# Attention and routed experts: weight parts out of the attention, two slot tiles per expert, gate logits on quarter columns, slot rows scaled on ScalarE

## The edit

ScalarE makes no high part and VectorE no low part inside the attention bodies; the high parts are then made as 12 in the routing, 9 while the rows are gathered, and 2 per expert tile. Every expert gets at least two slot tiles, so up to 28 tiles exist in the program (23 before), and the weights of expert e are waited for at tile 2e. The gate logits of a tile come from four products, each to its own 32 output partitions, a copy of these parts, and one product with a 0/1 matrix that sums them. ScalarE takes over the normalised rows of the last three tiles, the placing of the value and skip weights, and the scaling of the slot rows by the token number. The slot arithmetic rounds in float instead of shifting integers, and the order of work behind the last tile is changed.

```diff
+    LEAST = 2
+    SLOT_TILES = 2 * (C * B // P) + LEAST * (E - 2)
...
+        ACT_NORM2 = range(NT - 3, NT)
-        HI_START, HI_WAIT, HI_ROUTE, HI_EACH = 2, 2, 20, 2
-        HI_TILES = range(1, NT - 1)
-        LO_BODIES = range(2, NT - 1)
-        LO_EARLY, LO_EACH = 10, 3
+        HI_START, HI_ROUTE, HI_GATHER, HI_EACH = 2, 12, 9, 2
+        LO_EARLY, LO_FIRST, LO_EACH = 4, 3, 2
...
@@ scalar @@
-                if t == NT - 1:
-                    split_hi(HI_WAIT)
                 if t >= 1:
                     gate_copy(t - 1)
-                if t in HI_TILES:
-                    split_hi(1)
+                if t - 2 in ACT_NORM2:
+                    norm2(t - 2)
+            norm2(NT - 2)
             gate_copy(NT - 1)
+            parts_copy(NT - 2)
+            parts_copy(NT - 1)
+            norm2(NT - 1)
             split_hi(HI_ROUTE)
+            for t in range(NT):
+                act.wait_ge(hi_eq_done, 1)
+                act.activation(hi_token[:].rearrange("p (k t) s -> p t k s", k=TOPK)[:, t], hi_eq[:].rearrange("p (k t) s -> p t k s", k=TOPK)[:, t],
+                               ACT.Copy, scale=token_no[:, t:t + 1]).then_inc(hi_token_done, 1)
+            split_hi(HI_GATHER)
...
@@ vector @@
-            place_vs()
...
             for t in range(NT):
                 before, after = t >= 1, t + 1 < NT
+                if t >= 3:
+                    parts_copy(t - 3)
...
-                if t in LO_BODIES:
-                    split_lo(1)
                 if after:
                     normalise(t + 1)
-            decide(0)
+            parts_copy(NT - 3)
+            mark_late(0)
+            name_kind(0)
             residual(NT - 1)
             stats_2(NT - 1)
             mean_var2(NT - 1)
-            split_lo(1)
+            choose(0)
...
-            chain(v.tensor_copy(slot_i[:], slot_f[:]))
-            chain(v.tensor_scalar(hi_i[:], slot_i[:], 7, None, ALU.arith_shift_right))
+            chain(v.tensor_scalar(hi_up[:], slot_f[:], 1.0 / P, ROUND, ALU.mult, ALU.add))
...
-            for k in range(TOPK):
-                v.tensor_tensor(hi_token[:, k * NT:(k + 1) * NT, :], hi_eq[:, k * NT:(k + 1) * NT, :],
-                                token_no[:].rearrange("p (t a) -> p t a", a=1).to_broadcast([P, NT, ST]),
-                                ALU.mult).then_inc(hi_token_done, 1)
+            chain(v.tensor_scalar(hi_off[:], hi_up[:], -ROUND, float(-P), ALU.add, ALU.mult))
...
@@ tensor @@
-                    mm = pe.matmul(logits_of(t), resT[:, t % 2, c, :], w_centred[:, c, :], start=(c == 0), stop=(c == NCH - 1))
-                mm.then_inc(logits_ps, 1)
+                    mm = pe.matmul(parts_of(t)[c * GW:(c + 1) * GW, :], w_centred[:, c, :], resT[:, t % NRT, c, :], start=True, stop=True)
+                mm.then_inc(parts_ps, 1)
+
+            def gate_logits(t):
+                pe.wait_ge(pick_done, 1)
+                pe.wait_ge(parts_sb, t + 1)
+                pe.matmul(logits_of(t), parts[:, t % 2, :], pick[:], start=True, stop=True).then_inc(logits_ps, 1)
...
                 values(t)
+                if 2 <= t < NT - 1:
+                    gate_logits(t - 2)
...
             gate_turn(NT - 2)
+            gate_parts(NT - 3)
             gate_turn(NT - 1)
-            for t in range(NT - 3, NT):
-                gate_logits(t)
+            gate_parts(NT - 2)
+            gate_logits(NT - 3)
+            gate_logits(NT - 2)
+            gate_parts(NT - 1)
+            gate_logits(NT - 1)
...
-                if j < E:
-                    pe.wait_ge(hi_split, PIECES * (j + 1))
+                if j % LEAST == 0 and j < LEAST * E:
+                    pe.wait_ge(hi_split, PIECES * (j // LEAST + 1))
```

More of the change, by code:

```diff
@@ L47, in build_xattn_moe @@
     MIN_TILES = TOKENS * TOPK // P
-    SLOT_TILES = MIN_TILES + E - 1
+    LEAST = 2
+    SLOT_TILES = 2 * (C * B // P) + LEAST * (E - 2)
     ST = SLOT_TILES + 1
@@ L56, in build_xattn_moe @@
     PIECES = NCH
+    GW = P // NCH
     NXN = 3
+    NRT = 3
     NGRP = NT // 2
@@ L101, in build_xattn_moe @@
         shift = sb("shift", [P, NT, 1])
+        shift2 = sb("shift2", [P, NT, 1])
         stats2 = sb("stats2", [P, 2, 6])
@@ L108, in build_xattn_moe @@
         xn2 = host("xn2", [P, 2, D])
-        resT = sb("resT", [P, 2, NCH, P])
+        resT = sb("resT", [P, NRT, NCH, P])
         w_gate = sb("w_gate", [P, NCH, E])
-        w_centred = sb("w_centred", [P, NCH, E])
+        w_centred = sb("w_centred", [P, NCH, GW])
+        pick = sb("pick", [P, E])
+        parts = sb("parts", [P, 2, P])
         ones_f = sb("ones_f", [P, P])
@@ L135, in build_xattn_moe @@
         NC = 2 * E * NT
+        ROUND = 1.5 * 2 ** 23
+        MIDDLE = (P - 1) / 2
         incl = over_at("incl", "xn", 0, [P, E, 2, NT])
@@ L148, in build_xattn_moe @@
         slot_f = sb("slot_f", [P, TOPK, NT])
-        slot_i = sb("slot_i", [P, TOPK, NT], I32)
-        hi_i = sb("hi_i", [P, TOPK, NT], I32)
+        hi_up = sb("hi_up", [P, TOPK, NT])
+        hi_off = sb("hi_off", [P, TOPK, NT])
+        iota_up = sb("iota_up", [P, ST])
         lo_h = sb("lo_h", [P, TOPK, NT], F16)
@@ L225, in build_xattn_moe @@
         xn2_done = sem("xn2_done")
+        xn2_late_done = sem("xn2_late_done")
+        shift2_done = sem("shift2_done")
         gate_sum_ps = sem("gate_sum_ps")
@@ L230, in build_xattn_moe @@
         resT_sb = sem("resT_sb")
+        pick_done = sem("pick_done")
+        parts_ps = sem("parts_ps")
+        parts_sb = sem("parts_sb")
         logits_ps = sem("logits_ps")
@@ L262, in build_xattn_moe @@
         y_sb = sem("y_sb")
-        N_CONST = 13
+        N_CONST = 14
+        ACT_NORM2 = range(NT - 3, NT)
         HOT = NT // 2
         CHOICES = ((0, NT - 3), (NT - 3, NT))
-        HI_START, HI_WAIT, HI_ROUTE, HI_EACH = 2, 2, 20, 2
-        HI_TILES = range(1, NT - 1)
-        LO_BODIES = range(2, NT - 1)
-        LO_EARLY, LO_EACH = 10, 3
+        HI_START, HI_ROUTE, HI_GATHER, HI_EACH = 2, 12, 9, 2
+        LO_EARLY, LO_FIRST, LO_EACH = 4, 3, 2
         START_IDLE, PLACE_IDLE, VALS_IDLE, CHOICE_IDLE, ROUTE_IDLE, GATHER_IDLE, TURN_IDLE = 9, 1, 5, 6, 20, 14, 2
@@ L290, in logits_of, with logits_bank, parts_of @@
         def logits_of(t):
-            return (energy[:, 1, :] if t == NT - 1 else kv_bank if t == NT - 2 else small_bank)[:, 0:E]
+            return logits_bank(t)[:, 0:E]
+        def logits_bank(t):
+            return energy[:, 1, :] if t == NT - 1 else kv_bank if t == NT - 2 else small_bank
+        def parts_of(t):
+            return logits_bank(t)[:, P:2 * P]
         def x_ready(eng, t):
@@ L301, in store_rows @@
                 sp.dma_start(out[t * P:(t + 1) * P, :], res[:, t, :]).then_inc(residual_out if t < NT - 2 else last_residual_out, 16)
-                sp.wait_ge(xn2_done, t + 1)
+                if t in ACT_NORM2:
+                    sp.wait_ge(xn2_late_done, t - ACT_NORM2[0] + 1)
+                else:
+                    sp.wait_ge(xn2_done, t + 1)
                 sp.dma_start(rows2[t * P:(t + 1) * P, :], xn2[:, t % 2, :]).then_inc(rows2_out[t % 2], 16)
@@ L350, in _ @@
             pool.memset(wv_diag[:], 0.0).then_inc(zeroed, 1)
+            pool.memset(w_centred[:], 0.0).then_inc(consts, 1)
             pool.memset(below_h[:], 1.0).then_inc(zeroed, 1)
@@ L391, in root2 @@
                 pool.tensor_tensor(rstd2[:, t, :], mv2[:, t, 1:2], power[:], ALU.pow).then_inc(rstd2_done, 1)
+                if t in ACT_NORM2:
+                    pool.wait_ge(rstd2_done, t + 1)
+                    pool.tensor_scalar(shift2[:, t, :], mv2[:, t, 0:1], rstd2[:, t, 0:1], -1.0, ALU.mult, ALU.mult).then_inc(shift2_done, 1)
             root1(0)
-            pool.memset(steps128[:, 0:1], -1.0).then_inc(steps_done, 1)
+            pool.memset(steps128[:, 0:LEAST], -1.0).then_inc(steps_done, 1)
+            pool.tensor_scalar(iota_up[:], iota_st[:], ROUND, None, ALU.add).then_inc(steps_done, 1)
             pool.tensor_tensor(before_h[:], below_h[:], ones_h[:], ALU.subtract).then_inc(before_done, 1)
@@ L409, in _ @@
                     root1(i)
-                if t >= 1:
+                if t >= 1 and t - 1 not in ACT_NORM2:
                     norm2(t - 1)
             root2(NT - 1)
-            norm2(NT - 1)
             pool.wait_ge(slots_done, 1)
@@ L452, in _ @@
                     if_used(pool, used, j + NX, lambda: gather(j + NX))
-                clashes.append(pool.value_load(clash_i[0:1, j:j + 1], min_val=0, max_val=1))
+                clashes.append(pool.value_load(clash_i[0:1, j:j + 1], min_val=0, max_val=1) if j else None)
                 if_used(pool, used, j, lambda: add_rows(j))
@@ L473, in gate_copy @@
                 act.wait_ge(resT_ps, t + 1)
-                if t >= 2:
-                    act.wait_ge(logits_ps, t - 1)
-                act.copy(resT[:, t % 2], turned_rows(t).rearrange("p (c s) -> p c s", c=NCH)).then_inc(resT_sb, 1)
+                if t >= NRT:
```

(71 more changed lines are left out.)

## The program it belongs to

```python
def attn(pcd_up, pcd_down, Wq, Wk, Wv, Wskip):       # (16, 64, 512), (16, 64, 128)
    q, k, v = Wq @ pcd_up, Wk @ pcd_down, Wv @ pcd_down   # over the 64 channels
    p = softmax(q.T @ k / 8)                          # 512 x 128 for each batch
    return Wskip @ pcd_up + v @ p.T
def ffn(x, W_gate, b_gate, W_e, b_e):                 # 8 experts, 512 x 512 each
    _, top_idx = top_k(x @ W_gate + b_gate, 2)
    y = relu(x @ W_e + b_e)                           # only the two chosen count
    return mean(y of the two chosen)
x = x + attn(layernorm(x), ctx)                       # 1024 tokens of 512
x = x + ffn(layernorm(x), ...)
```

## Where the time went without the edit

| | |
|---|---|
| time, median of 3 | 155.61 us (155.61 to 156.51) |
| profiled execution, time and span | 154.19 us, 152.5 us |
| TensorE busy | 132.6 us |
| VectorE busy | 105.5 us |
| ScalarE busy | 82.3 us |
| GpSimd busy | 90.6 us |
| scatters, expert tiles | 20 |

### One profiled run, no edit

How to read it: one execution, slowest core, us unless ns; L and a number is a source line. 1 busy time by engine, 2 the same in 40 slices (tenths; PEclk the granted TensorE clock), 3 DMA queues, 4 the chain that set the end, 5 groups by cost and what they waited for, 6 DMA issues and landing times.

```text
span 152.5 us, 2939 instructions
## 1 busy us (share of the span) xinstructions
PE 132.6 (87%) x796; PEld 92.3 (61%) x796; DVE 105.5 (69%) x237; ACT 82.3 (54%) x236; POOL 90.6 (59%) x109
## 2 busy tenths in 40 slices
PE   6966999999999998996689999999999999999100
PEld 2334756646747636532268888888888888888000
DVE  0596998999999999899757999993445334442100
ACT  1359989998997983996015434342344222441100
POOL 7322449676637458500877788787887856455540
PEclk9999999999999999999999999999999999999955
DMA  3899999996311333964366587898998887768763
GB/s 84 270 374 354 387 388 384 387 393 259 142 74 64 140 130 113 274 246 142 94 182 193 151 139 140 142 149 164 163 184 164 155 156 110 77 81 121 80 73 56
DMA packets 14641, 28.12 MB, mean 184 GB/s; under 512 B 2337, under 2 KB 3361, under 8 KB 14497
## 3 DMA queue, kind: packets, MB, share of 16 engines
q0 software_dynamic: 4480, 10.49, 39.1%
q1 hardware_dynamic: 9504, 16.77, 31.2%
q10 hardware_dynamic: 640, 0.67, 1.5%
HBM read 18.49 MB, written 9.44 MB: 183 GB/s over the span
## 4 chain that ended last, share of the span: by engine, by line
PE 46%; DVE 21%; DMA 18%; issue 5%; ACT 3%; ACTq 1%; POOL 1%; POOLq 1%; DVEq 0%
PE energy L1018 24%; DMA out_dram<-ysb,scatter_i 13%; PE turned L1008 4%; PE energy L888 4%; DMA res<-in_x_dram 3%; DVE probs L598 3%; PE bank L898 3%; DVE negmax L588 3%; PE turned L907 2%; DMA xg<-normed_rows,gather_i 2%; PE bank L945 2%; DVE res L603 2%; PE bank L915 2%; DVE w_lo L686 2%; DVE stats L608 2%
## 5 line engine op out<-in xcount | busy, mean ns | idle before, releaser
L437 POOL DMA_INDIRECT out_dram<-ysb,scatter_i x20 | 32.0, 1602 | 15.0 <-ACT ysb L550 5.6
L543 ACT CAST xgT_hi<-turned 128x512 fp32r<-128x512 f32 x20 | 11.7, 587 | 35.7 <-PE turned L1008 35.7
L422 POOL DMA_INDIRECT xg<-normed_rows,gather_i x20 | 22.0, 1099 | 15.0 <-DVE gather_i L791 9.2
L815 DVE TENSOR_TENSOR ysb<-energy,b_rep 128x512 f32<-128x512 f32 x20 | 13.7, 687 | 20.5 <-PE energy L1018 20.5
L488 ACT ACTIVATE probs<-energy,negmax 128x128 f32<-128x128 f32 x64 | 22.8, 406 | 4.8 <-DVE negmax L588 4.8
L1018 PE MATMUL energy<-w_hi,xgT_hi 128*128 x80 | 23.3, 413 | 0.4 <-ACT xgT_hi L543 0.4
L1018 PE MATMUL energy<-w_hi,xgT_lo 128*128 x80 | 21.8, 394 | 0.0
L1018 PE MATMUL energy<-w_lo,xgT_hi 128*128 x80 | 21.7, 392 | 0.0
L686 DVE TENSOR_TENSOR w_lo<-w_raw,w_hi 128x512 fp32r<-128x512 f32 x32 | 21.0, 678 | 0.8 <-issue 0.8
L550 ACT ACTIVATE ysb<-ysb 128x512 f32<-128x512 f32 x20 | 12.6, 632 | 11.9 <-DVE ysb L815 11.9
L507 ACT CAST w_hi<-w_raw 128x512 fp32r<-128x512 f32 x32 | 18.3, 639 | 0.0
(11 more groups left out here) (122 smaller groups left out, 185.9 us busy)
## 6 DMA issues: line engine op xcount, KB each, us to landing
w_raw<-in_L_ffn_W_e_dram SPq DMA_DIRECT2D x8, 1024.0 KB, 12.8
out_dram<-res SPq DMA_DIRECT2D x8, 256.0 KB, 4.1
normed_rows<-xn SPq DMA_DIRECT2D x8, 256.0 KB, 2.3
b_rep<-in_L_ffn_b_e_dram SPq DMA_DIRECT2D x1, 1536.0 KB, 7.2
res<-in_x_dram SPq DMA_DIRECT2D x1, 1024.0 KB, 11.1
res<-in_x_dram ACTq DMA_DIRECT2D x2, 256.0 KB, 3.9
res<-in_x_dram SPq DMA_DIRECT2D x1, 512.0 KB, 5.8
b_rep<-in_L_ffn_b_e_dram SPq DMA_DIRECT2D x1, 512.0 KB, 3.7
```

What stands on the lines that cost most here:

```text
L422: pool.indirect_dma_start(xg[:, j % NX, :], None, rows2, bass.IndirectOffsetOnAxis(gather_i[:, j:j + 1], 0)).then_inc(gathered[j % NX], 16)
L437: pool.indirect_dma_start(out, bass.IndirectOffsetOnAxis(scatter_i[:, j:j + 1], 0), ysb[:, j % NG, :], None, bounds_check=TOKENS + P - 1, ...
```

## Measured

Change in run time: +1.6%.

The changed kernel took 157.18 us, median of four runs (156.25 to 158.22), against 155.61 us: ratio 1.0156, interval 1.0098 to 1.0214. The change is slower by 1.6% by that ratio, and the prediction was 152.8 us. The profiled execution took 156.25 us, with a span (first to last instruction) of 154.5 us, where it was 152.5 us before; 20 scatters ran in it, as before.

The account below looks back on a forecast made before the run. It took the attention's chain of waits to run on TensorE until 37 us, then VectorE, and GpSimd to pace the expert stage. Gains of 2.1 + 0.2 + 0.2 + 0.4 = 2.9 us gave 152.7 us; it predicted 152.8 us, range 150.6 to 155.4.

Parts of the forecast that it names:

- The expert stage should only shift.: From the slot list on: GpSimd sets the pace, its 20 tiles stay 20, no weight part becomes late; no gain counted.
- The strongest way to be slower: Expert stage: an expert with at most 128 choices gets two tiles; one more gather and scatter, 3.2 us, making 156 us.
- Attention: Attention bodies: VectorE loses a 0.59 us weight part, gains a 0.3 us copy; 0.3 us less for each of seven, 2.1 us.
- Moving the value weights' placing to ScalarE: Attention: ScalarE takes over the placing of the value weights; 0.2 us gained.
- Behind the last tile: After the last attention tile: the 0.82 us choice goes behind the residual, the last logits wait for more ScalarE work; 0.2 us gained.
- ScalarE's second norms: Behind the last tile: the last logits wait for more ScalarE work, two second norms and two copies; counted within the 0.2 us.
- Routing: Routing: the 0.57 us row scaling leaves VectorE, one step goes, a wider comparison and an extra step take some back; 0.4 us.
- The pace of the expert stage: Expert stage: GpSimd, with gather and scatter and 0.30 us of issue between them, sets its pace from the slot list on.
- The sum: Whole kernel: 2.1 + 0.2 + 0.2 + 0.4 = 2.9 us gained, from 155.6 to 152.7 us.

## Afterwards

### Why the prediction was wrong

- **Main cause of the slowdown: unused slot tiles on GpSimd, behind the last scatter.** The change lets the program hold 28 slot tiles (blocks of 128 rows for one expert) instead of 23; the data use 20 in both. GpSimd loads a flag and tests a condition for each tile that it skips, one 0.7 to 0.8 us after the other, and these stand behind the last scatter, the transfer that adds the last tile's results to the output. In the profile after, the last scatter starts 0.85 us earlier than before, but GpSimd's last condition comes 6.0 us behind that start instead of 1.7 us; the drain that ends its program then takes 3.3 us, and the span ends 9.7 us behind the scatter instead of 6.8 us: 2.9 us lost. With the flag load moved into the skipped branch, and nothing else, the changed kernel took 154.07 us instead of 157.18 us, and its end came 6.8 us behind the scatter again. The kernel before, with 28 tiles in its program and nothing else changed, took 157.91 us, and its end came 9.7 us behind the last scatter.

- **The step that failed: "The expert stage should only shift."** The prediction let everything from the slot list to the end start earlier and keep its length, so it put the five more tiles of the program at nothing. It counted the tiles that run, and that was right (20 scatters in both). It did not price the tiles that are skipped, although the kernel has an unconditional load for each, and the profile of the kernel before showed its three skipped tiles on GpSimd ending 1.7 us behind the last scatter's start. Three fitted beside the 4.8 us that the last scatter takes to land; eight did not, and the end grew by 2.9 us. The strongest way to be slower was named as one more tile that runs, and that did not happen.

- **The load, more than the condition, is what the skipped tiles cost.** A skipped tile took 0.8 us with the load and about 0.2 us without it ((146.3 - 145.1) / 6 in the run with the load moved); the branch itself is recorded with 45 ns. The Trainium skill (Advanced Engine Details and Errata, Control Flow Timing) gives about 108 ns for a compare-and-branch. By that figure of the Trainium skill alone, as an estimate, eight skipped tiles would be 0.9 us; the trace, with 5.6 us from the first of their conditions to the last, decides.

- **Attention: 2.1 us forecast from seven bodies, 1.1 us measured** from the first row maximum to the end of the last values. A body (one tile's turn in the attention) in the middle fell from 5.75 to 5.36 us, more than the 0.3 us forecast; but the forecast took the same for all seven, as if every body had held a weight part on VectorE and gate products on the chain. Five of the eight bodies held a weight part, and the first two gaps on the chain have neither: from energies to energies they took 5.21 and 5.78 us before, and 5.20 and 5.79 us after. The end gave some back: from the row maximum at 48.68 us before (47.41 us after) to the end of the last values took 9.03 us instead of 8.81 us. Moving the value weights' placing to ScalarE gave 0.64 us where 0.2 was forecast, as its three copies had taken 0.72 us of the chain. In the profiled execution tile 1's rows landed 0.71 us later, which hid it; in three runs of variants of the change they were ready 0.3 to 0.4 us later than in the profile before, and in the old kernel with 28 tiles 0.3 us later, so the old kernel varies there too, and no run shows that the change has a part in it.

- **Behind the last tile: 0.2 us of gain forecast, 0.9 us of loss measured** (1.04 lost up to the last residual, 0.10 won from it to the last logits). The prediction saw VectorE's choice of experts for the first five tiles (0.82 us) move behind the last residual, but not that the copy of tile 5's gate parts had been put ahead of it. That copy waits for products which TensorE makes only behind the last values, so the residual, whose data were there at 56.44 us, started at 58.10 us, where it had been before. With the residual put first it started 0.05 us behind the last values. The forecast that ScalarE's second norms would be on the path did not come true in the change, where they ended 0.38 us before the copy of the last turned tile; with the residual first, that copy followed directly on them.

- **Routing: 0.4 us forecast, 0.38 us measured** from the last logits to the slot list, and for the reasons given: the scaling of 0.57 us left VectorE, while the wider comparison (0.64 for 0.56 us) and the one-hot rows (2.50 for 2.41 us) took 0.17 us back. The twelve parts and eight scalings on ScalarE end at 70.2 us, just ahead of VectorE's one-hot rows at 70.9 us.

- **The pace of the expert stage.** The prediction gave it to GpSimd from the slot list on. On the chain TensorE sets it first, with 3.2 us for a tile until 120 us before and until 110 us after; then come GpSimd and the landings of the scatters. GpSimd's own round of gather and scatter also took 3.2 us, so no term of the sum hung on this.

- **The sum.** Up to the last scatter the change brought 0.85 us in the profiled execution, or 1.56 us without the later landing of the rows, instead of 2.9 us, and the end took 2.9 us. With the flag loads only in the tiles that run, the change is at a ratio of 0.9955 (0.9907 to 1.0003), a gain that can hardly be told from none.

### What to carry to other kernels

Where a program holds more blocks than the data use, price the skipped ones too, and on the engine that issues the last transfer: whatever its sequencer must walk through behind that transfer is hidden at most as long as the transfer takes to land. Put loads that only a used block needs inside its condition. When work is moved out of a stage, follow the in-order queue of each engine at the stage's end: one early copy that waits for late products can give back what the whole stage had saved.

### What the runs showed of the hardware

- GpSimd's drain at the end took 3335 ns in each of the profiles in which it started after the last scatter had landed (the changed kernel, as it was and with two other orders of work behind the last tile, and the old kernel with 28 tiles). Where it started before the landing (the kernel before, and the changed kernel with the loads moved), it lasted 4.6 and 5.1 us and ended about 1.5 us behind the drain of SyncE, which waits for the same landing. So a late start of it costs more than the walk's overhang over the landing: in the changed kernel the walk ended 1.1 us behind SyncE's drain (150.9 for 149.8 us), and the end came 2.9 us later.
- The choice of five tiles on VectorE took 0.82 us before, while GpSimd normalised rows (2.15 us from 57.19 us on), and 0.36 us after, when GpSimd ran only one operation on a single column beside it (0.27 us). The Trainium skill (Trainium Architecture — The Big Picture, What this means for kernel authors) says that of the engines only VectorE and GpSimd contend for their SBUF port, with an exclusive lock. The two numbers agree with the contention; but the choice ended at 58.10 us, 1.2 us before the normalisation's record does, so a lock held for the whole of that operation is not what the record shows. Nor was all of VectorE's work slower: the residual beside the same normalisation took 0.68 us, as in the changed kernel. No run here takes the normalisation away alone.
